# Folding a layer norm of a layer norm into one, and moving a residual add from GpSimd to ScalarE

## The chip, the cores and the metric

The kernel runs on one core of a Trainium2 chip. The metric is the time of one execution in device microseconds; the median of three runs stands for a kernel.

## What is computed

The reference has three parts: a convolutional token tower, a sparse attention over the 80 channels of each batch element, and a mixture of experts. Cut to what the change touches:

```python
def _layernorm(x, axis=-1, eps=1e-05):
    m = jnp.mean(x, axis=axis, keepdims=True)
    v = jnp.var(x, axis=axis, keepdims=True)
    return (x - m) / jnp.sqrt(v + eps)

h = _L0_tok_ref(x, ...)                       # (64, 80, 512)
h = h + _L0_attn_ref(_layernorm(h), ...)      # inside: xn = LN(x) * gamma + beta, ..., return x + out
h = h + _L0_ffn_ref(_layernorm(h), ...)
```

So attention normalises a tensor that is already normalised (xn is the layer norm of xa = LN(h)), and its residual is h + xa + out. gamma and beta are applied later, when xn has been transposed.

## The kernel before, in words

The kernel is written with one instruction list for each engine and semaphores between them; the order of the work is written out by hand. `tokens_and_attention` (lines 36 to 704) makes the first two parts, `experts` (from line 707) the third. The first is a loop of 64 steps, one for each batch element, with three stages under way at once: a step does the convolution tower of element b, the pair network that scores pairs of channels for element p = b - 1, and the attention itself for element a = b - 2. `schedule` (line 172) unrolls two steps, loops over pairs of steps, and unrolls the last two.

In a step TensorE (PE) runs four convolution layers (`layer`, lines 292 to 305). A layer's product goes to PSUM tile Y; ScalarE (ACT) takes a tanh of one half (`gate`, L443), VectorE (DVE) multiplies (L578) and adds the residual (L581), and ACT copies the new x to the places from which the next layer reads (`top_copy`, L449 and L451). Between the layers PE does eight chunks of the pair network (L328): DVE makes differences `pair` (L591; in a step four passes over 800 elements and two over 1600), ACT applies a relu (L456), PE multiplies, ACT applies a second relu (L463).

The tail of the step holds the normalisation. PE makes the tower's output (L380), ACT writes it as `h` [80 x 512] (L503). DVE then does: statistics of h (L597), aggregation (L600), variance plus epsilon (`veps`, L602); GpSimd (POOL) raises it to the power -1/2 (L267); DVE makes `xa` (L682), statistics of xa, aggregation, veps; POOL the second power; DVE makes `xn` (L691). Between the first veps and xa DVE copies a part of x (L679) that the next layer 0 needs. On PE the tail is: last chunk, `start` (L282), `third` (L341), the first half of layer 0 of the next element (L299), `turn`, the transposes of xn (L317 to L320), the second half of layer 0 (L304), and the output product of attention (L393). ACT scales and shifts the transposed xn (L521). PE multiplies it by W1 at the head of the next step (L348), ACT copies the product to `hT` (L472), and DVE's differences read hT. After xn DVE adds the attention's output to `hx` = h + xa (L697) and the sum is stored.

hx is made by POOL (L263) in the next step, after the first of the difference passes (L262 waits on diff_done). It has two slots in turn, and is read at L697 a step later. ACT's list at the head of a step is: gate(0), hT, `absolute` (L412), one `condition` (L420), top_copy(0), the relus of pair. SyncE issues the transfers; none of them is in the change.

Of the kernel before, what the change touches and what calls it, by code (L numbers as in the profile page):

```python
# [8 lines left out]
ALU = mybir.AluOpType  # L9
ACT = mybir.ActivationFunctionType  # L10
# [3 lines left out]
LN_EPS = 1e-5  # L14
# [14 lines left out]
def at_least(eng, sem, value):  # L29

    if isinstance(value, int) and value <= 0:
        return
    eng.wait_ge(sem, value)


def tokens_and_attention(nc, t, later=()):

    B, CC, T = t["xT"].shape[0] - 2, *t["xT"].shape[1:]
    L, S = t["conv_w"].shape[1], t["tok_w"].shape[1]
    D = 2 * T  # L40
# [8 lines left out]
    NCH = S // CH  # L49
# [3 lines left out]
    with ExitStack() as ctx:  # L53
        def sb(name, shape, dt=F32):
            return ctx.enter_context(nc.sbuf_tensor(name, shape, dt))
# [4 lines left out]
        def sem(name):  # L60
            return ctx.enter_context(nc.semaphore(name))
# [26 lines left out]
        minus_half = sb("minus_half", [128, 1])  # L88
# [9 lines left out]
        gated = sb("gated", [128, D])  # L98

        h = sb("h", [S, D])  # L100
        xa = sb("xa", [S, D])
        hx = sb("hx", [S, 2, D])
        xn = sb("xn", [S, D])
        stats = sb("stats", [S, 2, 6])
        mv = sb("mv", [S, 2, 2])
        turn = sb("turn", [1, 1])
        veps = sb("veps", [S, 2])
        rstd = sb("rstd", [S, 2])

        xnT = sb("xnT", [128, KD, S])  # L110
        hT = sb("hT", [128, S])
# [43 lines left out]
        abs_done, abs1_done, recip_done, soft_done = sem("abs_done"), sem("abs1_done"), sem("recip_done"), sem("soft_done")  # L155
        th_done, gated_done = sem("th_done"), sem("gated_done")
        h_done, ln_chain, veps_done, rstd_done = sem("h_done"), sem("ln_chain"), sem("veps_done"), sem("rstd_done")
        xa_done, xn_done, hx_done = sem("xa_done"), sem("xn_done"), sem("hx_done")
        xnT_psum, xnT_done, hT_psum, hT_done = sem("xnT_psum"), sem("xnT_done"), sem("hT_psum"), sem("hT_done")
        qkv_psum, qkv_done = sem("qkv_psum"), sem("qkv_done")  # L160
        diff_done, pair_done, z_done, r2_done, w3_done = sem("diff_done"), sem("pair_done"), sem("z_done"), sem("r2_done"), sem("w3_done")
# [5 lines left out]
        h1_done = sem("h1_done")  # L167
# [4 lines left out]
        def schedule(eng, step, start):  # L172

            start(0, 0)
            step(0, 0, True, False, False)
            step(0, 1, True, True, False)
            with eng.Fori(1, B // 2) as n:
                step(n, 0, True, True, True)  # L180
                step(n, 1, True, True, True)
            step(B // 2, 0, False, True, True)
            step(B // 2, 1, False, False, True)
# [53 lines left out]
        @block.gpsimd  # L237
        def _(pool):
            pool.iota(key_no[:, :], [[1, 1]], base=0, channel_multiplier=1,
                      allow_small_or_imprecise_dtypes=True).then_inc(consts, 1)  # L240
            pool.wait_ge(zeros_set, 1)
            pool.wait_ge(consts, 1)
            pool.affine_select(out=ident[:, :], in_=ident[:, :], compare_op=ALU.not_equal, fill=1.0,
                               base=0, pattern=[[-1, 128]], channel_multiplier=1).then_inc(consts, 1)
            pool.affine_select(out=off_diag[:, :], in_=off_diag[:, :], compare_op=ALU.not_equal, fill=0.0,
                               base=0, pattern=[[-1, S]], channel_multiplier=1).then_inc(consts, 1)

            pool.wait_ge(tok_w_in, 16 * 5)
            pool.tensor_scalar(bn_rstd[:, :], bn_var, BN_EPS, None, ALU.add).then_inc(const_chain, 1)
            pool.wait_ge(const_chain, 1)  # L250
            pool.tensor_tensor(bn_rstd[:, :], bn_rstd[:, :], minus_half[:, :], ALU.pow).then_inc(const_chain, 1)

            def step(n, o, tok, prs, att):
                b, e = 2 * n + o, o % 2
                if att:
                    a = b - 2
                    pool.wait_ge(sim_back, 64 * a + 64)
                    if not tok:
                        pool.wait_ge(idx_done, a)
                    pool.tensor_tensor(sim[:, :], sim_in[:, :], off_diag[:, :], ALU.mult).then_inc(sim_done, 1)  # L260
                if prs:
                    pool.wait_ge(diff_done, NCH * (b - 1) + 1)  # L262
                    pool.tensor_tensor(hx[:, 1 - e, :], h[:, :], xa[:, :], ALU.add).then_inc(hx_done, 1)  # L263
                if tok:
                    for k in range(2):
                        pool.wait_ge(veps_done, 2 * b + k + 1)
                        pool.tensor_tensor(rstd[:, k:k + 1], veps[:, k:k + 1], minus_half[0:S, :],  # L267
                                           ALU.pow).then_inc(rstd_done, 1)
            schedule(pool, step, lambda n, o: None)


# [134 lines left out]
        def _(act):  # L406
# [3 lines left out]
            def absolute(n, o):  # L410
                act.wait_ge(cond_done, 2 * n + o + 1)
                act.activation(cabs[:, :], C[:, :], ACT.Abs).then_inc(abs_done, 1)  # L412
# [23 lines left out]
            def step(n, o, tok, prs, att):  # L436
                b, p, a = 2 * n + o, 2 * n + o - 1, 2 * n + o - 2
                e = o % 2

                def gate(l):  # L440
                    if tok:
                        act.wait_ge(conv_done, L * b + l + 1)
                        act.activation(th[CC:, :], Y[0:CC, 0:D], ACT.Tanh, bias=gate_b[:, l:l + 1],  # L443
                                       scale=0.5).then_inc(th_done, 1)
# [14 lines left out]
                def relu(c):  # L459
                    if prs:  # L460
                        act.wait_ge(z_done, NCH * p + c + 1)
                        at_least(act, w3_done, 2 * p - 1 + c // 4)
                        act.activation(r2[:, c, :], Z[c % 2][:, 0:CW], ACT.Relu, bias=b2).then_inc(r2_done, 1)  # L463
# [6 lines left out]
                if prs:  # L470
                    act.wait_ge(hT_psum, p + 1)
                    act.activation(hT[:, :], X[:, KD * S:KD * S + S], ACT.Copy).then_inc(hT_done, 1)  # L472
                if tok:
                    absolute(n, o + 1)
                    condition(n, o, [L - 1])
# [24 lines left out]
                if tok:  # L500
                    act.wait_ge(tok_done, b + 1)
                    at_least(act, hx_done, b)
                    act.activation(h[:, :], C[0:S, 0:D], ACT.Identity, bias=tok_b).then_inc(h_done, 1)  # L503
                relu(7)
                if tok:
# [12 lines left out]
                if tok:  # L518
                    act.wait_ge(xnT_psum, b + 1)
                    for k in range(KD):  # L520
                        ins = act.activation(xnT[:, k, :], X[:, S * k:S * k + S], ACT.Identity,  # L521
                                             bias=beta[:, k:k + 1], scale=gamma[:, k:k + 1])
                    ins.then_inc(xnT_done, 1)
            def first(n, o):
                absolute(n, o)
                condition(n, o, range(L - 1))
                for part in ("top", "bottom", "fifth"):
                    upsampled(n, o, part)
            schedule(act, step, first)


        @block.vector
        def _(dve):
# [36 lines left out]
            def step(n, o, tok, prs, att):  # L570
                b, p, a = 2 * n + o, 2 * n + o - 1, 2 * n + o - 2
                e = o % 2
# [20 lines left out]
                                      hT[:, :].unsqueeze(1).to_broadcast(shape),  # L593
                                      ALU.subtract).then_inc(diff_done, hi - lo)

                def stats_of(k, src):
                    dve.bn_stats(stats[:, k, :], src).then_inc(ln_chain, 1)  # L597

                def variance(k):
                    dve.bn_aggr(mv[:, k, :], stats[:, k, :]).then_inc(ln_chain, 1)  # L600
                    dve.wait_ge(ln_chain, 4 * b + 2 * k + 2)
                    dve.tensor_scalar(veps[:, k:k + 1], mv[:, k, 1:2], LN_EPS, None, ALU.add).then_inc(veps_done, 1)  # L602

                conv_out(0)
                if prs:
                    dve.wait_ge(hT_done, p + 1)
# [63 lines left out]
                                      pinv[:, :].unsqueeze(2).to_broadcast([S, NH, HD]), ALU.mult).then_inc(ao_done, 1)  # L670
                if tok:
                    dve.wait_ge(h_done, b + 1)
                    stats_of(0, h[:, :])
                if tok:
                    dve.wait_ge(ln_chain, 4 * b + 1)
                    dve.memset(turn[:, :], 0.0)
                    variance(0)
                    dve.wait_ge(x_top, 5 * b + 6)
                    dve.tensor_copy(xc[0:CC, 1 - e, 0, 0:D - 2], xs[0:CC, 4:2 + D]).then_inc(xc_top, 1)  # L679
                    dve.wait_ge(rstd_done, 2 * b + 1)  # L680
                    at_least(dve, hx_done, b)
                    dve.tensor_scalar(xa[:, :], h[:, :], mv[:, 0, 0:1], rstd[:, 0:1], ALU.subtract,  # L682
                                      ALU.mult).then_inc(xa_done, 1)
                    dve.wait_ge(xa_done, b + 1)
                    stats_of(1, xa[:, :])
                    dve.wait_ge(ln_chain, 4 * b + 3)
                    dve.memset(turn[:, :], 0.0)
                    variance(1)
                    dve.wait_ge(rstd_done, 2 * b + 2)
                    at_least(dve, xnT_psum, b)  # L690
                    dve.tensor_scalar(xn[:, :], xa[:, :], mv[:, 1, 0:1], rstd[:, 1:2], ALU.subtract,  # L691
                                      ALU.mult).then_inc(xn_done, 1)
                if att:
                    dve.wait_ge(wo_done, a + 1)
                    dve.wait_ge(hx_done, a + 1)
# [894 lines left out]
```

## Time and profile before

| | us |
|---|---|
| median of 3 runs | 3666.41 |
| lowest, highest | 3655.08, 3670.32 |
| span of the profiled execution | 3651.6 |

The profiled execution's own time is not listed apart from the three runs; its span lies 3.5 us under the lowest of them. The span reaches from the first to the last instruction. "Granted clock" is the share of full speed (2.4 GHz) that TensorE was allowed; the other level is 1.2 GHz. A row of the order of time gives an instruction's start, its duration and, in brackets, how long its engine sat idle before it and which instruction ended that. PEld is TensorE's loading of weights, which overlaps its products.

### The profile page before, as it was taken

The numbers are of one execution on the slowest core, as the hardware profiler recorded it, in microseconds if no ns is written. First come the engines' busy times: TensorE is split into PE (matmuls) and PEld (weight loads), VectorE is DVE, ScalarE is ACT, GpSimd is POOL, SyncE is SP. The second block draws the span as 40 slices with busy tenths as digits, with TensorE's granted clock in tenths as the row PEclk, the third lists the DMA queues.
The fourth block names the chain that finished last, engine by engine and source line by source line (L and its number), as shares of the span: only waits on it lengthen the run. The fifth ranks groups of instructions, "written<-read, shape, count | busy, mean of one in ns | idle before, by whom it ended". The sixth has DMA issues, their size and how long they took to land. (4 is left out here: it accounts for less than half of the span.)

```text
span 3651.6 us, 45741 instructions
## 1 busy us (share of the span) xinstructions
PE 3219.3 (88%) x13030; PEld 1778.7 (49%) x13031; DVE 2368.6 (65%) x4108; ACT 1940.5 (53%) x3163; POOL 480.2 (13%) x706
## 2 busy tenths in 40 slices
PE   6888888888888888888888888669999989999998
PEld 2333333333333333333333333666555568888886
DVE  4878878788888888878788788563332224334334
ACT  4777767777777777777777777111332211111111
POOL 0101101011010010110101101112222202111111
PEclk8989989999999999999999999558999999999999
DMA  4000000000000000000000000522443322212211
GB/s 127 21 17 20 22 15 22 17 20 20 17 22 19 18 20 18 20 19 17 22 16 20 20 17 21 169 70 84 135 130 111 103 81 84 90 58 74 99 58 46
DMA packets 105814, 180.55 MB, mean 49 GB/s; under 512 B 28954, under 2 KB 42603, under 8 KB 105260
## 3 DMA queue, kind: packets, MB, share of 16 engines
q1 hardware_dynamic: 92332, 135.96, 11.6%
q0 software_dynamic: 13440, 44.05, 3.8%
q8 instruction: 24, 0.39, 0.0%
q14 instruction: 18, 0.15, 0.0%
HBM read 112.17 MB, written 67.80 MB: 49 GB/s over the span
## 5 line engine op out<-in xcount | busy, mean ns | idle before, releaser
L299 PE MATMUL Y<-xs,conv_w 128*128 128x512 f32 x1028 | 555.7, 666 | 141.5 <-ACT xs L449 127.7
L591 DVE TENSOR_TENSOR pair<-hT 128x800 f32<-128x800 f32 (+1 forms) x384 | 546.8, 1451 | 4.3 <-ACT hT L472 0.4
L328 PE MATMUL Z<-pair,w 128*64 128x400 f32 x2048 | 451.5, 542 | 91.6 <-ACT pair L456 91.6
L456 ACT ACTIVATE pair<-pair,vectors 128x800 f32<-128x800 f32 (+1 forms) x384 | 445.7, 1176 | 2.7 <-DVE pair L591 1.1
L299 PEld LDWEIGHTS Y<-xs,conv_w 128*128 128x128 f32 x1028 | 189.3, 205 | 451.9 <-ACT xs L449 232.2
L1424 ACT ACTIVATE region<-ffn_GU 128x512 f32<-128x512 f32 x80 | 47.9, 599 | 534.3 <-PE ffn_GU L1372 485.0
L463 ACT ACTIVATE r<-Z,vectors 128x400 f32<-128x400 f32 x512 | 289.9, 591 | 54.9 <-PE Z L328 45.4
L328 PEld LDWEIGHTS Z<-pair,w 128*64 128x64 f32 x2048 | 115.7, 139 | 399.5 <-ACT pair L456 231.4
L1459 DVE TENSOR_TENSOR ffn_hid_lo<-region,ffn_hid_hi 128x512 fp32r<-128x512 f32 x80 | 55.3, 692 | 374.0 <-ACT ffn_hid_hi L1434 374.0
L267 POOL TENSOR_TENSOR rstd<-veps,minus_half 80x1 f32<-80x1 f32 x128 | 72.5, 567 | 1600.2 <-DVE veps L602 1600.2
L449 ACT ACTIVATE xs<-xs 64x512 f32<-64x512 f32 x256 | 161.0, 629 | 223.1 <-DVE xs L581 220.0
L304 PE MATMUL Y<-xc,conv_w 128*128 128x512 f32 x514 | 267.3, 601 | 0.0
L1193 PE MATMUL ffn_RGU<-region,ffn_x_T 128*128 x704 | 257.8, 489 | 1.5 <-ACT ffn_x_T L1217 1.5
L1370 PE MATMUL ffn_GU<-ffn_x_hi,ffn_w_hi 128*128 128x512 f32 x640 | 253.5, 396 | 1.4 <-DVE ffn_x_lo L1442 1.4
L1371 PE MATMUL ffn_GU<-ffn_x_lo,ffn_w_hi 128*128 128x512 f32 x640 | 253.3, 396 | 0.0
L1372 PE MATMUL ffn_GU<-ffn_x_hi,ffn_w_lo 128*128 128x512 f32 x640 | 253.3, 396 | 0.0
L560 DVE RECIPROCAL cabs<-cabs 128x256 f32<-128x256 f32 x130 | 227.7, 1752 | 4.2
L578 DVE SCALAR_TENSOR_TENSOR gated<-th,Y 64x512 f32<-64x512 f32 x256 | 177.0, 691 | 74.9 <-ACT th L443 69.0
L443 ACT ACTIVATE th<-Y,gate_b 64x512 f32<-64x512 f32 x256 | 174.5, 682 | 59.5 <-PE Y L304 54.8
L420 ACT ACTIVATE xc<-soft,vectors 64x512 f32<-64x512 f32 x259 | 186.0, 718 | 11.1 <-DVE soft L567 4.6
L697 DVE TENSOR_TENSOR h<-G,hx 80x512 f32<-80x512 f32 x64 | 43.9, 687 | 214.5 <-PE G L393 214.5
L581 DVE SCALAR_TENSOR_TENSOR xs<-gated,xs 64x512 f32<-64x512 f32 x256 | 176.9, 691 | 8.7
(193 smaller groups left out, 5449.9 us busy)
## 6 DMA issues: line engine op xcount, KB each, us to landing
y_d<-ffn_y SPq DMA_DIRECT2D x88, 256.0 KB, 2.5
sim_d<-sim_rows SPq DMA_DIRECT2D x64, 200.0 KB, 1.9
idx_all<-idx_d SPq DMA_DIRECT2D x64, 200.0 KB, 2.7
h_d<-h SPq DMA_DIRECT2D x64, 160.0 KB, 2.0
ffn_h_in<-h_d SPq DMA_DIRECT2D x40, 256.0 KB, 2.8
xn_d<-ffn_xn SPq DMA_DIRECT2D x40, 256.0 KB, 2.1
region<-xn_d SPq DMA_DIRECT2D x10, 1024.0 KB, 9.5
region<-h_d SPq DMA_DIRECT2D x10, 1024.0 KB, 11.7
```

The costliest lines, as they stand in the source:

```text
L299: pe.matmul(Y[:, 0:D], conv_w[:, l, m, :], xs[:, 2 * m:2 * m + D], start=(m == 0), stop=False)
L304: pe.matmul(Y[:, 0:D], conv_w[:, l, 2, :], xc[:, e, l, :], start=False, stop=True).then_inc(conv_done, 1)
L328: mm = pe.matmul(Z[c % 2][PG * m:PG * m + PG, 0:CW], w2[:, :], pair[:, c, :, HALF * m:HALF * m + HALF], start=True, stop=True)
L420: act.activation(xc[CC:, e, l, :].rearrange("p (t s) -> p t s", s=2), soft[q, l // 2, :].unsqueeze(2).to_broadcast([CC, T, 2]), ACT.Identi ...
L456: act.activation(pair[:, lo:hi, :, :], pair[:, lo:hi, :, :], ACT.Relu, bias=b1).then_inc(pair_done, hi - lo)
L463: act.activation(r2[:, c, :], Z[c % 2][:, 0:CW], ACT.Relu, bias=b2).then_inc(r2_done, 1)
L560: dve.reciprocal(cabs[:, q], cabs[:, q]).then_inc(recip_done, 1)
L591: dve.tensor_tensor(pair[:, lo:hi, :, :].rearrange("p c i j -> p (c i) j"), hT[:, CH * lo:CH * hi].unsqueeze(2).to_broadcast(shape), hT[:, ...
L1193: mm = pe.matmul(GU[q][:, 0:2 * I], xT[:, q, k, :], eg_w[:, k, bass.ds(e, 1), :].squeeze(1), start=(k == 0), stop=(k == KD - 1))
L1370: pe.matmul(out, a_hi, b_hi, start=first, stop=False)
L1371: pe.matmul(out, a_hi, b_lo, start=False, stop=False)
L1372: return pe.matmul(out, a_lo, b_hi, start=False, stop=final)
```

## The change

The statistics of xa follow from those of h: its mean is 0 and its variance v / (v + eps). So xn = (h - m) / sqrt(v (1 + eps) + eps^2), with one pass over h; two columns of veps (v + eps, and v (1 + eps) + eps^2) go to POOL in one power. xa is not made any more. h + xa becomes h (1 + r) - m r, with r the first column of the power, in one ACT pass with a scale (`hx_scale`) and a bias (`hx_shift`) for each row, which DVE makes after xn. The pass stands in ACT's list right after the copy of hT.

```diff
@@ -98,14 +98,15 @@
         gated = sb("gated", [128, D])
 
         h = sb("h", [S, D])
-        xa = sb("xa", [S, D])
         hx = sb("hx", [S, 2, D])
         xn = sb("xn", [S, D])
-        stats = sb("stats", [S, 2, 6])
-        mv = sb("mv", [S, 2, 2])
+        stats = sb("stats", [S, 6])
+        mv = sb("mv", [S, 2])
         turn = sb("turn", [1, 1])
         veps = sb("veps", [S, 2])
         rstd = sb("rstd", [S, 2])
+        hx_scale = sb("hx_scale", [S, 1])
+        hx_shift = sb("hx_shift", [S, 1])
 
         xnT = sb("xnT", [128, KD, S])
         hT = sb("hT", [128, S])
@@ -258,14 +259,10 @@
                     if not tok:
                         pool.wait_ge(idx_done, a)
                     pool.tensor_tensor(sim[:, :], sim_in[:, :], off_diag[:, :], ALU.mult).then_inc(sim_done, 1)
-                if prs:
-                    pool.wait_ge(diff_done, NCH * (b - 1) + 1)
-                    pool.tensor_tensor(hx[:, 1 - e, :], h[:, :], xa[:, :], ALU.add).then_inc(hx_done, 1)
                 if tok:
-                    for k in range(2):
-                        pool.wait_ge(veps_done, 2 * b + k + 1)
-                        pool.tensor_tensor(rstd[:, k:k + 1], veps[:, k:k + 1], minus_half[0:S, :],
-                                           ALU.pow).then_inc(rstd_done, 1)
+                    pool.wait_ge(veps_done, 2 * b + 2)
+                    pool.tensor_tensor(rstd[:, :], veps[:, :], minus_half[0:S, :].to_broadcast([S, 2]),
+                                       ALU.pow).then_inc(rstd_done, 1)
             schedule(pool, step, lambda n, o: None)
 
 
@@ -470,6 +469,11 @@
                 if prs:
                     act.wait_ge(hT_psum, p + 1)
                     act.activation(hT[:, :], X[:, KD * S:KD * S + S], ACT.Copy).then_inc(hT_done, 1)
+                if prs:
+                    act.wait_ge(coef_done, 2 * p + 2)
+                    at_least(act, h1_done, p - 1)
+                    act.activation(hx[:, p_slot, :], h[:, :], ACT.Identity, bias=hx_shift[:, :],
+                                   scale=hx_scale[:, :]).then_inc(hx_done, 1)
                 if tok:
                     absolute(n, o + 1)
                     condition(n, o, [L - 1])
@@ -500,6 +504,7 @@
                 if tok:
                     act.wait_ge(tok_done, b + 1)
                     at_least(act, hx_done, b)
+                    at_least(act, xn_done, b)
                     act.activation(h[:, :], C[0:S, 0:D], ACT.Identity, bias=tok_b).then_inc(h_done, 1)
                 relu(7)
                 if tok:
@@ -592,14 +597,6 @@
                                       hT[:, CH * lo:CH * hi].unsqueeze(2).to_broadcast(shape),
                                       hT[:, :].unsqueeze(1).to_broadcast(shape),
                                       ALU.subtract).then_inc(diff_done, hi - lo)
-
-                def stats_of(k, src):
-                    dve.bn_stats(stats[:, k, :], src).then_inc(ln_chain, 1)
-
-                def variance(k):
-                    dve.bn_aggr(mv[:, k, :], stats[:, k, :]).then_inc(ln_chain, 1)
-                    dve.wait_ge(ln_chain, 4 * b + 2 * k + 2)
-                    dve.tensor_scalar(veps[:, k:k + 1], mv[:, k, 1:2], LN_EPS, None, ALU.add).then_inc(veps_done, 1)
 
                 conv_out(0)
                 if prs:
@@ -670,26 +667,24 @@
                                       pinv[:, :].unsqueeze(2).to_broadcast([S, NH, HD]), ALU.mult).then_inc(ao_done, 1)
                 if tok:
                     dve.wait_ge(h_done, b + 1)
-                    stats_of(0, h[:, :])
-                if tok:
-                    dve.wait_ge(ln_chain, 4 * b + 1)
+                    dve.bn_stats(stats[:, :], h[:, :]).then_inc(ln_chain, 1)
+                    dve.wait_ge(ln_chain, 2 * b + 1)
                     dve.memset(turn[:, :], 0.0)
-                    variance(0)
+                    dve.bn_aggr(mv[:, :], stats[:, :]).then_inc(ln_chain, 1)
+                    dve.wait_ge(ln_chain, 2 * b + 2)
+                    dve.tensor_scalar(veps[:, 0:1], mv[:, 1:2], LN_EPS, None, ALU.add).then_inc(veps_done, 1)
+                    dve.tensor_scalar(veps[:, 1:2], mv[:, 1:2], 1.0 + LN_EPS, LN_EPS * LN_EPS, ALU.mult,
+                                      ALU.add).then_inc(veps_done, 1)
                     dve.wait_ge(x_top, 5 * b + 6)
                     dve.tensor_copy(xc[0:CC, 1 - e, 0, 0:D - 2], xs[0:CC, 4:2 + D]).then_inc(xc_top, 1)
-                    dve.wait_ge(rstd_done, 2 * b + 1)
+                    dve.wait_ge(rstd_done, b + 1)
+                    at_least(dve, xnT_psum, b)
+                    dve.tensor_scalar(xn[:, :], h[:, :], mv[:, 0:1], rstd[:, 1:2], ALU.subtract,
+                                      ALU.mult).then_inc(xn_done, 1)
                     at_least(dve, hx_done, b)
-                    dve.tensor_scalar(xa[:, :], h[:, :], mv[:, 0, 0:1], rstd[:, 0:1], ALU.subtract,
-                                      ALU.mult).then_inc(xa_done, 1)
-                    dve.wait_ge(xa_done, b + 1)
-                    stats_of(1, xa[:, :])
-                    dve.wait_ge(ln_chain, 4 * b + 3)
-                    dve.memset(turn[:, :], 0.0)
-                    variance(1)
-                    dve.wait_ge(rstd_done, 2 * b + 2)
-                    at_least(dve, xnT_psum, b)
-                    dve.tensor_scalar(xn[:, :], xa[:, :], mv[:, 1, 0:1], rstd[:, 1:2], ALU.subtract,
-                                      ALU.mult).then_inc(xn_done, 1)
+                    dve.tensor_scalar(hx_scale[:, :], rstd[:, 0:1], 1.0, None, ALU.add).then_inc(coef_done, 1)
+                    dve.tensor_scalar(hx_shift[:, :], rstd[:, 0:1], mv[:, 0:1], -1.0, ALU.mult,
+                                      ALU.mult).then_inc(coef_done, 1)
                 if att:
                     dve.wait_ge(wo_done, a + 1)
                     dve.wait_ge(hx_done, a + 1)
```

(The declarations that are left out replace xa by hx_scale and hx_shift and the semaphore xa_done by coef_done.)

## Rows read from the trace of the kernel before

**Rows 1.** The page, part 1: engine, busy us (share of span) x instructions.
```profile
PE 3219.3 (88%) x13030; PEld 1778.7 (49%) x13031; DVE 2368.6 (65%) x4108; ACT 1940.5 (53%) x3163; POOL 480.2 (13%) x706
```

**Rows 2.** One line's view (L691, xn): duration, first and last start, who waited.
```profile
L691 DVE TENSOR_SCALAR xn<-xa,mv,rstd x64: 541/542/544, 61.1 to 2263.8; 80x512 f32<-80x512 f32 x64
...
  PEld X L319: 40.0, 32
  PE X L319: 13.5, 31
```

**Rows 3.** Windows, four steps: length, busy us of each engine (instructions), granted clock, DMA.
```profile
1210.65:1247.52 36.87, 32.36 (x123) 13.91 (x125) 28.33 (x48) 26.07 (x41) 3.40 (x4) 0.87 0.06 18
1247.52:1283.05 35.53, 30.93 (x123) 13.34 (x125) 28.63 (x48) 26.07 (x41) 3.40 (x4) 0.91 0.07 19
1283.05:1316.55 33.50, 28.20 (x123) 12.24 (x125) 28.73 (x48) 26.07 (x41) 3.56 (x4) 1.00 0.06 20
1316.55:1350.32 33.77, 28.59 (x123) 12.30 (x125) 29.00 (x48) 26.07 (x41) 3.48 (x4) 0.99 0.06 20
```

**Rows 4.** Timeline, full-clock tail: start, duration (us), instruction, [idle before <-releaser].
```profile
1285.67 0.54 DVE L682 TENSOR_SCALAR xa<-h,mv,rstd 80x512 f32<-80x512 f32 x1
...
1286.18 1.98 PE L299 MATMUL Y<-xs,conv_w 128*128 128x512 f32 x4 [0.19 <-ACT xs L433]
...
1286.24 0.69 DVE L597 BATCH_NORM_STATS2 stats<-xa 80x6 f32<-80x512 f32 x1
...
1287.18 0.15 DVE L602 TENSOR_SCALAR veps<-mv 80x1 f32<-80x1 f32 x1
...
1287.99 0.54 DVE L691 TENSOR_SCALAR xn<-xa,mv,rstd 80x512 f32<-80x512 f32 x1 [0.66 <-POOL rstd L267]
...
1288.59 0.49 PE L319 MATMUL X<-ident,xn 80*128 80x80 f32 x4 [0.43 <-DVE xn L691]
...
1290.89 0.69 DVE L697 TENSOR_TENSOR h<-G,hx 80x512 f32<-80x512 f32 x1 [2.35 <-PE G L393]
```

**Rows 5.** Timeline, the tail of a low-clock step: the first weights for the transposes.
```profile
1254.66 0.14 PEld L319 LDWEIGHTS X<-ident,xn 80*128 80x128 f32 x1 [0.24 <-issue]
```

**Rows 6.** Timeline, the head of the step that follows rows 4.
```profile
1291.74 0.24 ACT L472 ACTIVATE hT<-X 128x80 f32<-128x80 f32 x1 [0.56 <-PE X L348]
...
1291.87 0.59 ACT L412 ACTIVATE cabs<-C 128x512 f32<-128x512 f32 x1
1292.33 0.69 DVE L581 SCALAR_TENSOR_TENSOR xs<-gated,xs 64x512 f32<-64x512 f32 x1
...
1293.05 3.91 DVE L591 TENSOR_TENSOR pair<-hT 128x800 f32<-128x800 f32 x3
1293.23 0.63 ACT L449 ACTIVATE xs<-xs 64x512 f32<-64x512 f32 x1
...
1296.79 0.68 ACT L443 ACTIVATE th<-Y,gate_b 64x512 f32<-64x512 f32 x1 [0.58 <-PE Y L304]
...
1298.78 0.69 DVE L578 SCALAR_TENSOR_TENSOR gated<-th,Y 64x512 f32<-64x512 f32 x1
```

**Rows 7.** Lines' views of L591 (1292 to 1298 us) and L263 (whole run): ns min/median/max.
```profile
L591 DVE TENSOR_TENSOR pair<-hT x4: 968/1003/2062, 1293.1 to 1297.4; 128x800 f32<-128x800 f32 x4
...
L263 POOL TENSOR_TENSOR hx<-h,xa x64: 1946/1955/2024, 67.6 to 2269.8; 80x512 f32<-80x512 f32 x64
```

**Rows 8.** Groups by line, 400 to 2400 us: busy us, mean ns, idle before.
```profile
L521 ACT ACTIVATE xnT<-X,vectors 128x80 f32<-128x80 f32 x216 | 72.7, 417 | 57.2 <-PE X L319 57.2
...
L472 ACT ACTIVATE hT<-X 128x80 f32<-128x80 f32 x54 | 12.8, 238 | 30.9 <-PE X L348 30.9
```

**Rows 9.** Timeline, around layer 3 of a step.
```profile
1238.92 0.63 ACT L449 ACTIVATE xs<-xs 64x512 f32<-64x512 f32 x1 [3.02 <-DVE xs L581]
...
1239.61 1.98 PE L299 MATMUL Y<-xs,conv_w 128*128 128x512 f32 x4 [0.95 <-ACT xs L449]
...
1243.41 0.68 ACT L443 ACTIVATE th<-Y,gate_b 64x512 f32<-64x512 f32 x1
```

More of the change, by code:

```diff
@@ L157, in tokens_and_attention @@
         h_done, ln_chain, veps_done, rstd_done = sem("h_done"), sem("ln_chain"), sem("veps_done"), sem("rstd_done")
-        xa_done, xn_done, hx_done = sem("xa_done"), sem("xn_done"), sem("hx_done")
+        coef_done, xn_done, hx_done = sem("coef_done"), sem("xn_done"), sem("hx_done")
         xnT_psum, xnT_done, hT_psum, hT_done = sem("xnT_psum"), sem("xnT_done"), sem("hT_psum"), sem("hT_done")
@@ L438, in step @@
                 e = o % 2
+                p_slot = (e + 1) % 2
                 def gate(l):
```

## The prediction

> **What bounds the kernel now.** Vector Engine (DVE), ScalarE (ACT), TensorE (PE) and GpSimd (POOL) are told apart first on the page: PE is busy 3219 us of the 3651.6 us span, DVE 2369, ACT 1941, POOL 480 [rows 1]. No engine is full, so the share says little, and the stage has to be read. The normalisation sits in the token and attention loop: its last multiply runs 64 times from 61.1 to 2263.8 us, so a step takes (2263.8 - 61.1) / 63 = 34.96 us [rows 2]. What comes after 2300 us is not touched.
>
> Second, the view by windows, cut at four steps in a row [rows 3]. The reader is to see that DVE and ACT have the same work in each (some 28.7 and 26.07 us) and that the steps still take 36.87, 35.53, 33.50 and 33.77 us: the granted clock of TensorE, at 0.87 and 0.91 in the first two, at 1.00 and 0.99 in the others, makes the difference. A step with a stretch at the low level (1.2 GHz) costs 36.20 - 33.64 = 2.57 us more.
>
> Third, the order of time in the tail of a full-clock step, where the removed work stands [rows 4]. PE starts the first half of layer 0 at 1286.18 and ends it at 1288.16; the transposes of xn come next in its list and start at 1288.59, idle 0.43 us for xn. xn itself waited for POOL's second power. So here the normalisation ends the wait, by 0.43 us and no more. Over the run PE waited 13.5 us in 31 steps for it [rows 2], the same 0.43 us each. In a low-clock step PE comes to the transposes' weights from its own work, and the view names nothing of DVE as the releaser ("issue") [rows 5]: there the normalisation is hidden.
>
> Fourth, the head of the step [rows 6]. From the residual add at 1290.89 [rows 4] to the attention work DVE has no idle time; ACT, after copying hT, goes through abs, the condition and the copy of x (L449), on which PE's next layer waits. Both are close: x is ready for L449 at 1292.33 + 0.69 = 1293.02 and ACT comes to it at 1293.23. The layer's tanh (L443) ends at 1296.79 + 0.68 = 1297.47, DVE's use of it (L578) starts at 1298.78: 1.31 us later. There DVE ends last.
>
> **The change, part by part.** *Chain to xn.* Between the start of xa (1285.67) and that of xn (1287.99) lie 2.32 us [rows 4]: xa itself (0.54), the second statistics (0.69), their aggregation, a memset, the second veps (0.15) and the wait for the second power (0.66). All of it goes; a veps (0.15) comes in ahead of the one power. xn takes xa's place and ends at 1285.67 + 0.15 + 0.54 = 1286.36, not at 1288.53. PE can use it only at 1288.16: worth **0.43 us in a full-clock step, nothing in a low-clock one**, 13.5 us together. PE's own layer is late next.
>
> *The power on 80x2 instead of 80x1.* The wait for one column was 0.66 us [rows 4]; POOL's dearest row here is 1.96 us for 80x512 [rows 7]. Lower end 0.66, upper 1.96, taken at 0.66 as two columns are next to one. Even the upper end makes xn end by 1286.36 + 1.30 = 1287.66, still ahead of PE's 1288.16; a cheaper power gains nothing either, as xn is hidden by then.
>
> *Scale and shift, two 80x1 operations on DVE*, some 0.15 us each, between xn and the residual add. Behind xn DVE idles 2.35 us for PE [rows 4]: nothing; without that cover 0.3 us a step. Their wait on hx_done concerns the pass of the step before, long over; likewise the new wait on xn_done ahead of ACT's h.
>
> *POOL's add goes.* It lasts 1.955 us and starts inside the three difference passes of DVE [rows 7]. In the step shown these passes take 3.91 us together [rows 6], the shortest of the four 800-wide passes 968 ns, the middle 1003, the longest 2062 [rows 7]: the one beside POOL's add is longer by 2.06 - 0.97 = 1.09 us. I take all of it as a gift to DVE: upper end 1.09, lower end 0 if something else makes that pass long. No other row offers such a cause: the four passes have one shape and one set of operands. POOL's wait on diff_done goes with the add, so the power no longer queues behind it. The Trainium skill ("SBUF — State Buffer", Who interferes with whom) says that a DVE operation with two SBUF inputs and a GpSimd operation that reads SBUF block one another for the whole instruction; by that the price would be 1.96 us. The row, with 1.09, decides; the cap below makes the sum the same.
>
> *The pass on ACT* comes right behind the hT copy, ahead of abs, condition, L449 and the relus of pair, which all move back. The trace has no 80x512 ACT operation from SBUF with both a scale and a bias per row. A 64x512 copy (L449) takes 0.63 us [rows 6]; the two row operands cost 417 - 238 = 179 ns at 128x80 [rows 8]; together 0.81. Abs starts 0.13 us after hT, whose copy lasts 0.24 [rows 6], so successors overlap by 0.11. Lower end 0.63 - 0.11 = 0.52 (row operands free), upper 0.84 (no overlap, and a hand-over of 0.03 as between the end of L581 at 1293.02 and DVE's next start at 1293.05), taken **0.70**, the copy with both operands and the overlap, since the pass has the form of the dearer row. It needs the residual add of the step before in order to reuse its slot: that ends at 1290.89 + 0.69 = 1291.58 [rows 4], the pass could start at 1291.87; both follow the same PE work, so no new wait.
>
> *What these two make of the step.* L449 has only 0.21 us of slack, so PE's layer and the tanh come 0.70 us later counted from hT, and the slack of 1.31 us at L578 shrinks to 0.61. DVE would like to be 1.09 us early, and now waits for the tanh: it gains 0.61 less 0.03 of hand-over, **0.58 us a step**, and idles some 0.5 us there. With 0.52 on ACT it would be 0.76, with 0.84 it would be 0.44. ACT is late until the L449 ahead of layer 3, where it waits 3.02 us for DVE [rows 9], and that absorbs it. PE, 0.70 late with its chunk ahead of layer 3, has 0.95 us of idle time there, and loses 0.70 + 0.58 - 0.95 = 0.33; layer 3's product is next read by a tanh that starts without any wait for PE [rows 9]: nothing.
>
> **Sum.** 63 steps x 0.58 = 36.5, plus 13.5: 50.0 us. With the bounds of ACT: 41 to 61. The profiled span is 3651.6 us; its time with what lies around it is not listed apart, and the lowest time, 3655.1, leaves 3.5 us for that. By this the profiled execution would take 3655 - 50 = 3605, and the median of 3666.4, 0.3% above, 3666.4 - 50.0 = **3616 us**.
>
> **The clock, and the rivals.** The sum holds with as many low-clock steps as now: 32, the 31 others being those where PE waited for xn [rows 2]. The change moves work by fractions of a microsecond and so where the lows fall. A low-clock step will stand 2.57 + 0.43 = 3.0 us above another. The clock decides between the first four cases:
>
> Main case, 26 to 38 low steps: 3598 to 3634 us. Chance 0.48. For it: what PE does in the tail before the clock falls is not edited.
>
> Fewer low steps, some 20: 3616 - 12 x 3.0 = 3580. PE idles less, as DVE, on which it waits, does less. The Trainium skill ("TensorE: Matmul & The Clock Gate", Part 1) says that activity lifts the clock and idle time lowers it; by that rule this case follows. Against it: the edit takes out idle time at the head of the step and 0.43 us behind the place where the clock has already fallen. Chance 0.18.
>
> More low steps, 39 to 54, the shorter step meeting the low oftener: 3637 to 3682. Chance 0.21, a quarter of it still faster by over 0.5%.
>
> **The slower side**: nearly every step goes low, from 55 on (23 more x 3.0 = 69 against 50, 19 us up: above 0.5%); with all 64, 3616 + 96 = 3712 us. For it: a low step is followed by another in two of the four steps shown [rows 3]; against: full-clock steps always came back. Chance 0.07.
>
> The change not doing what it says: the long difference pass stays at 2.06 us, and only the 13.5 us are left: 3653, as the ACT pass fits into the 1.31 us. Chance 0.06, since the POOL add is the only thing beside it.
>
> **Numbers.** A measurement of this kernel can tell some 0.5% (18 us) from no change. Faster: 0.48 + 0.18 + 0.05 = 0.71; slower 0.07; the same 0.22. The range takes in the main case, most of both clock cases and the stay of the long pass: 3575 to 3658.
>
> **What would show it.** Right: POOL busy falls by 64 x 1.96 = 125 us; no 800-wide difference pass of some 2 us; PE never waits for xn; DVE waits about 0.5 us more a step for the tanh at the second layer; full-clock steps of some 33.5 - 1.0 = 32.5 us. Wrong: a difference pass still at 2 us (then not POOL), DVE not waiting at L578 and full-clock steps under 32.3 (ACT cheaper), L449 more than 0.9 us later (ACT dearer), or low-clock steps outside 26 to 38, which moves the time by 3 us each.

## The result, and the profile after

The changed kernel took 3542.3 us (median of 4 runs, 3528.9 to 3578.5) against 3668.4 (3655.1 to 3671.6): ratio 0.967, interval 0.962 to 0.973. It is faster, as forecast, but by 126 us where 50 were predicted, and below the stated range. The profiled execution took 3542.5 us with a span of 3539.5 (before: 3651.6).

The page's busy row answers to [rows 1]:

```profile
PE 3148.7 (89%) x13030; PEld 1764.5 (50%) x13031; DVE 2219.8 (63%) x3980; ACT 1985.3 (56%) x3227; POOL 341.9 (10%) x578
```

POOL lost 138 us (its adds made 125), DVE 149, ACT gained 45. The view by windows, cut at ACT's writes of h as in [rows 3] (length, busy us by engine, granted clock, DMA):

```profile
348.24:384.62 36.38, 32.31 (x123) 14.02 (x125) 25.96 (x46) 26.80 (x43) 1.04 (x2) 0.87 0.06 18
...
1614.42:1649.18 34.76, 30.70 (x123) 13.28 (x125) 26.10 (x46) 26.80 (x42) 1.04 (x2) 0.91 0.06 19
1649.18:1681.47 32.29, 28.03 (x123) 12.39 (x125) 26.46 (x46) 26.77 (x42) 1.56 (x2) 1.00 0.07 21
1681.47:1713.77 32.30, 27.92 (x123) 12.32 (x125) 26.45 (x46) 26.81 (x43) 1.48 (x2) 1.00 0.07 21
```

A full-clock step takes 32.29 us where it took 33.50 to 33.52; a low-clock one 34.7 to 36.4 (before: 35.4 to 36.9). The low steps have to be counted as well. With the whole loop cut into its 63 steps, 33 steps had a granted clock under 0.95 before, and 17 have it now. From the first write of h to the last the loop went from 2202.6 to 2087.9 us, 114.7 less. At full clock throughout it would have gone from 63 x 33.52 to 63 x 32.29: **77.5 us are the step itself, the other 37.2 are fewer and other low-clock steps**. (The profiled execution before was faster than the median of its kernel, so the loops differ by 115 us and the medians by 126.)

The order of time of one full-clock step answers to [rows 4] and [rows 6]. Its tail:

```profile
1226.06 0.69 POOL L264 TENSOR_TENSOR rstd<-veps,minus_half 80x2 f32<-80x2 f32 x1 [23.74 <-DVE veps L676]
...
1226.78 0.54 DVE L682 TENSOR_SCALAR xn<-h,mv,rstd 80x512 f32<-80x512 f32 x1 [0.20 <-POOL rstd L264]
...
1227.16 1.98 PE L296 MATMUL Y<-xs,conv_w 128*128 128x512 f32 x4 [0.18 <-ACT xs L430]
...
1227.24 0.14 DVE L685 TENSOR_SCALAR hx_scale<-rstd 80x1 f32<-80x1 f32 x1
1227.30 0.20 DVE L686 TENSOR_SCALAR hx_shift<-rstd,mv 80x1 f32<-80x1 f32 x1
...
1228.98 0.44 PE L316 MATMUL X<-ident,xn 80*128 80x80 f32 x4
...
1231.22 0.69 DVE L692 TENSOR_TENSOR h<-G,hx 80x512 f32<-80x512 f32 x1 [3.72 <-PE G L390]
```

xn ends at 1227.32, PE's layer is still running, and PE starts the transposes at 1228.98 out of its own list, 4.94 us after h (1224.04) instead of 5.54. The two coefficient operations lie in DVE's wait of 3.72 us. Its head:

```profile
1232.07 0.24 ACT L471 ACTIVATE hT<-X 128x80 f32<-128x80 f32 x1 [0.56 <-PE X L345]
1232.25 0.81 ACT L475 ACTIVATE hx<-h,hx_shift,hx_scale 80x512 f32<-80x512 f32 x1
...
1232.97 0.57 ACT L409 ACTIVATE cabs<-C 128x512 f32<-128x512 f32 x1
1233.38 2.95 DVE L596 TENSOR_TENSOR pair<-hT 128x800 f32<-128x800 f32 x3
...
1234.31 0.63 ACT L448 ACTIVATE xs<-xs 64x512 f32<-64x512 f32 x1
...
1237.87 0.68 ACT L442 ACTIVATE th<-Y,gate_b 64x512 f32<-64x512 f32 x1 [0.58 <-PE Y L301]
...
1238.58 0.69 DVE L583 SCALAR_TENSOR_TENSOR gated<-th,Y 64x512 f32<-64x512 f32 x1 [0.46 <-ACT th L442]
```

The three difference passes take 2.95 us, not 3.91; the pass on ACT lasts 0.81 us and puts L448 (L449 before) at 2.24 us after hT, before 1.49; DVE, early, waits 0.46 us for the tanh. The four 800-wide passes of this step, after [rows 7]:

```profile
L596 DVE TENSOR_TENSOR pair<-hT x4: 970/986/1142, 1233.4 to 1236.8; 128x800 f32<-128x800 f32 x4
```

None is near 2 us any more.

### The profile page after: what moved, and what is told of

It is laid out like the page before. It is cut to its first block and busy times, and to the rows that moved or that the text cites. A ratio compares the mean times of both kernels' runs of the same rounds, so it can differ in the third digit from the quotient of the medians.

```text
span 3539.5 us, 45425 instructions
## 1 busy us (share of the span) xinstructions
PE 3148.7 (89%) x13030; PEld 1764.5 (50%) x13031; DVE 2219.8 (63%) x3980; ACT 1985.3 (56%) x3227; POOL 341.9 (10%) x578
## 5 line engine op out<-in xcount | busy, mean ns | idle before, releaser
L296 PE MATMUL Y<-xs,conv_w 128*128 128x512 f32 x1028 | 537.8, 648 | 128.2 <-ACT xs L448 112.4
L325 PE MATMUL Z<-pair,w 128*64 128x400 f32 x2048 | 439.7, 529 | 91.3 <-ACT pair L455 91.3
L596 DVE TENSOR_TENSOR pair<-hT 128x800 f32<-128x800 f32 (+1 forms) x384 | 481.5, 1281 | 4.3 <-ACT hT L471 0.4
L583 DVE SCALAR_TENSOR_TENSOR gated<-th,Y 64x512 f32<-64x512 f32 x256 | 177.1, 692 | 105.8 <-ACT th L442 101.9
L448 ACT ACTIVATE xs<-xs 64x512 f32<-64x512 f32 x256 | 161.0, 629 | 141.9 <-DVE xs L586 138.8
L264 POOL TENSOR_TENSOR rstd<-veps,minus_half 80x2 f32<-80x2 f32 x64 | 45.1, 704 | 1576.0 <-DVE veps L676 1576.0
L1220 ACT ACTIVATE ffn_h_T<-ffn_RHP 96x256 f32<-96x256 f32 x88 | 33.4, 380 | 277.0 <-PE ffn_RHP L1177 277.0
```

The costliest lines, as they stand in the source:

```text
L296: pe.matmul(Y[:, 0:D], conv_w[:, l, m, :], xs[:, 2 * m:2 * m + D], start=(m == 0), stop=False)
L325: mm = pe.matmul(Z[c % 2][PG * m:PG * m + PG, 0:CW], w2[:, :], pair[:, c, :, HALF * m:HALF * m + HALF], start=True, stop=True)
L596: dve.tensor_tensor(pair[:, lo:hi, :, :].rearrange("p c i j -> p (c i) j"), hT[:, CH * lo:CH * hi].unsqueeze(2).to_broadcast(shape), hT[:, ...
```

## The experiments

"Filled" means with three products on TensorE that nobody reads, described below. A median is over 4 to 10 executions; a ratio is to the kernel before as timed beside it, where its median was 3659 to 3668 us. "Full step" is the median of the profiled steps with a granted clock of 1.00, "low" the number of the 63 steps under 0.95; both are of one profiled execution. How firm the number of lows is, the times of the other executions tell: they lie within 10 us for the fold alone and 4 us for the late pass, but within 50 us for the changed kernel, some 16 lows at 3.1 us each (35.39 us, the mean of its low steps, less 32.29).

| kernel | full step, us | low | median, us | ratio to before (interval) |
|---|---|---|---|---|
| before | 33.52 | 33 | 3666 | |
| after | 32.29 | 17 | 3542 | 0.967 (0.962 to 0.973) |
| fold only | 32.96 | 40 | 3661 | 0.9986 (0.9974 to 0.9999) |
| ScalarE pass only | 32.92 | 34 | 3616 | 0.987 (0.985 to 0.989) |
| before, filled | 33.52 | 1 | 3562 | 0.972 (0.969 to 0.974) |
| after, filled | 32.29 | 1 | 3486 | 0.951 (0.949 to 0.953) |
| fold only, filled | 32.97 | 1 | 3526 | 0.962 (0.959 to 0.964) |
| pass only, filled | 32.94 | 0 | 3525 | 0.961 (0.959 to 0.964) |
| after, pass late | 31.93 | 38 | 3595 | 0.982 (0.981 to 0.984) |
| after, pass late, filled | 31.87 | 1 | 3458.5 | 0.945 (0.943 to 0.946) |
| after, 0.4 us more on DVE | 32.82 | 32 | 3611 | 0.987 (0.985 to 0.989) |
| after, filled at the head | 32.29 | 24 | 3542 | 0.967 (0.965 to 0.969) |

**The fold alone** (edit against the changed kernel).

```diff
+                    pool.wait_ge(coef_done, b)
+                    pool.wait_ge(diff_done, NCH * (b - 1) + 1)
+                    pool.tensor_tensor(hx[:, 1 - e, :], h[:, :], xa[:, :], ALU.add).then_inc(hx_done, 1)
...
-                    act.activation(hx[:, p_slot, :], h[:, :], ACT.Identity, bias=hx_shift[:, :],
-                                   scale=hx_scale[:, :]).then_inc(hx_done, 1)
...
+                    dve.tensor_scalar(xa[:, :], h[:, :], mv[:, 0:1], rstd[:, 0:1], ALU.subtract,
+                                      ALU.mult).then_inc(coef_done, 1)
```

> The fold alone: one normalisation to xn, but xa is still made (after xn, off the path) and GpSimd still adds h + xa beside the difference passes. Theory (both parts act on their own path, each worth what its wait was): the transposes start about 0.6 us earlier in a full-clock step (5.54 to 4.94 us after h), so such a step goes from 33.50 to about 32.9 us; the long difference pass stays at 2.06 us; a low-clock step stays within 0.2 us. Rival (only GpSimd's add mattered): full-clock step stays at 33.5. On the clock: the theory that low-clock steps depend on where a step falls gives no direction for their number; the rival that they come from TensorE's idle time gives a number between 33 and 17, as a part of the idle time goes.

Windows of its profile, and its line's view of the difference passes (four of 800 and two of 1600 elements, one step; the last number of 968/1421/2059 ns is the longest):

```profile
963.08:996.39 33.31, 28.45 (x123) 12.39 (x125) 28.12 (x45) 26.07 (x42) 3.37 (x3) 0.99 0.07 20
996.39:1031.76 35.37, 30.77 (x123) 13.20 (x125) 27.48 (x45) 26.07 (x41) 3.73 (x3) 0.91 0.06 19
1031.76:1065.43 33.67, 28.84 (x123) 12.38 (x125) 28.48 (x46) 26.08 (x42) 3.30 (x3) 0.98 0.06 20
1065.43:1102.28 36.85, 32.36 (x123) 13.63 (x125) 27.31 (x44) 26.06 (x41) 3.00 (x3) 0.87 0.06 18
1102.28:1139.14 36.86, 32.36 (x123) 13.99 (x125) 27.30 (x45) 26.07 (x42) 3.00 (x3) 0.87 0.06 18
```

```profile
L594 DVE TENSOR_TENSOR pair<-hT x6: 968/1421/2059, 1151.2 to 1162.9; 128x800 f32<-128x800 f32 x4, 128x1600 f32<-128x1600 f32 x2
```

The full-clock step fell by 0.56 us and the long pass stayed (2.06 us; a 1600-wide one takes 1.82), as the theory has it. The time hardly fell (3661 us): 40 steps run at the low clock. Only 3 steps are at full clock throughout here; the filled fold below has 62. A step that is better by itself gave nothing, because the lows took it back. The rival on the clock (a number between 33 and 17) is out.

**The ScalarE pass alone** (edit against the kernel before).

```diff
-                    pool.tensor_tensor(hx[:, 1 - e, :], h[:, :], xa[:, :], ALU.add).then_inc(hx_done, 1)
...
+                    act.activation(hx[:, (e + 1) % 2, :], h[:, :], ACT.Identity, bias=hx_shift[:, :],
+                                   scale=hx_scale[:, :]).then_inc(hx_done, 1)
...
+                    dve.tensor_scalar(hx_scale[:, :], rstd[:, 0:1], 1.0, None, ALU.add).then_inc(coef_done, 1)
+                    dve.tensor_scalar(hx_shift[:, :], rstd[:, 0:1], mv[:, 0, 0:1], -1.0, ALU.mult,
+                                      ALU.mult).then_inc(coef_done, 1)
```

> The ScalarE pass alone: both normalisations stay, h + xa is made by ScalarE with a scale and a bias for each row, GpSimd's add is gone. Theory: no difference pass of 2 us, VectorE waits about 0.45 us a step for the tanh of the second layer, the transposes start 5.54 us after h as before; full-clock step 33.50 - 0.56 = 32.95 us, low-clock steps shorter by about 0.5. Together with the fold alone the two gains add to about 1.2 us. Rival (the pass on ScalarE costs what GpSimd's add gave back): full-clock step 33.5. Number of low-clock steps: as for the fold alone.

DVE's waits for the tanh, in the view of L583 over the whole run (us, times):

```profile
L583 DVE SCALAR_TENSOR_TENSOR gated<-th,Y x256: 691/692/693, 30.2 to 2214.9; 64x512 f32<-64x512 f32 x128
...
  ACT th L442: 103.7, 133
```

Before they were 69.0 us, 69 times: one wait a step more, as forecast. Full-clock step 32.92, low steps 34: of the 50 us gained, 63 x 0.60 = 38 are the step at full clock, and the number of lows hardly changed. The profiled loop itself went down by 40 us.

**Both kernels with TensorE kept at work in the tail.** Three products that nobody reads, in idle time ahead of the upsampling:

```diff
+                        for _ in range(3):
+                            pe.matmul(X[:, 400:512], w1[:, 0, :], wqkv[:, 0, 0:112], start=True, stop=True)
                     pe.wait_ge(gated_done, L * b + L)
                     upsample(n, o + 1)
```

> The kernel before, with three products nobody reads (128x112, all 128 rows) put on TensorE in its idle time of 0.93 us ahead of the upsampling, where the clock falls. Theory (the clock falls because of what TensorE does in the tail, and the low-clock steps are the difference between 33.5 and 35.0 us a step): no low-clock steps in the loop, every step about 33.5 us, span about 3652 - 62 x 1.5 = 3558 us. Rival (the lows come from elsewhere or the products delay the tail): low-clock steps stay, time within 1% of before.

> The changed kernel with the same three products. Theory: no low-clock steps, every step about 32.3 us, span about 3540 - 62 x 0.84 = 3487 us; against the filled kernel before the change is then worth 64 x 1.2 = 75 us, about 2.1%, and the rest of the 126 us measured is the change in the number of low-clock steps. Rival (the change itself is worth 2 us a step): the gap between the two filled kernels stays at 110 us or more.

Two windows of the filled kernel before, then two of the filled changed kernel:

```profile
692.08:725.57 33.49, 29.05 (x129) 12.98 (x131) 28.73 (x48) 26.07 (x41) 3.47 (x4) 1.00 0.06 20
725.57:759.06 33.49, 29.17 (x129) 13.05 (x131) 28.72 (x48) 26.07 (x41) 3.63 (x4) 1.00 0.06 20
```

```profile
669.71:702.02 32.31, 28.70 (x129) 13.07 (x131) 26.46 (x46) 26.82 (x43) 1.39 (x2) 1.00 0.07 21
702.02:734.29 32.27, 28.81 (x129) 13.13 (x131) 26.44 (x46) 26.79 (x43) 1.57 (x2) 1.00 0.07 21
```

The lows are gone from the loop but for its first step, in both, and the times came within 4 and 1 us of those worked out from full-clock steps. The change by itself is worth 3561.8 - 3486.2 = 75.6 us. So the 126 us hold 76 us of change; the other 50 came by way of the clock.

> The fold alone, with the three products that keep TensorE's clock up in the tail. Theory (the fold is worth what TensorE waited for xn, in every step once all are at full clock): all steps about 32.98 us, 3562 - 62 x 0.54 = 3528 us. Rival (the single full-clock step seen in the fold alone was no typical one): 3562 us.

> The ScalarE pass alone, with the same three products. Theory: all steps about 32.92 us, 3562 - 62 x 0.60 = 3525 us; with the fold's 34 us the two add up to 71 of the 76 us between the filled kernels. Rival (the two parts need one another): clearly less than 71 together.

With the lows out of the way the fold is worth 36.0 us and the pass 36.5, together 72.5 of 75.6: two gains that add within 3 us, on two paths. (These two ran on another chip than the filled pair; the median of the kernel before was 3666 to 3667 us on both.)

**The same products elsewhere.** They stand ahead of the second layer, in the 1.66 us that TensorE idles there, and write to the tile W:

```diff
+                if tok and prs:
+                    for _ in range(3):
+                        pe.matmul(W[:, 400:512], w1[:, 0, :], wqkv[:, 0, 0:112], start=True, stop=True)
                 conv_layer(1)
```

> The changed kernel with the same three products, but at the head of the step, in TensorE's idle time of 1.66 us ahead of the second layer. Theory (the clock falls because of the tail alone): low-clock steps remain, time within the scatter of the changed kernel, 3529 to 3578 us. Rival (any work in idle time keeps the clock up): no low-clock steps, 3487 us.

```profile
936.93:971.68 34.75, 31.37 (x129) 14.09 (x131) 26.18 (x46) 26.78 (x42) 1.04 (x2) 0.91 0.06 19
971.68:1003.99 32.31, 28.56 (x129) 13.12 (x131) 26.44 (x46) 26.82 (x42) 1.46 (x2) 1.00 0.07 21
...
1165.73:1200.46 34.73, 31.32 (x129) 14.04 (x131) 26.17 (x46) 26.83 (x42) 1.04 (x2) 0.91 0.06 19
```

24 low steps remain (in an execution of 3563.9 us, the longest of its five) and the median is that of the changed kernel. The idle gaps ahead of the tail's two small products, 0.69 and 0.33 us, stayed as they were. So it is TensorE's work in the tail that decides, not its idle time at large. The products in the tail both fill an idle gap there and use 128 rows beside products of 64; which of the two holds the clock no run separates.

**A longer step.** To the changed kernel is added one memset on DVE, 392 ns in the trace, ahead of the first 1600-wide difference pass:

```diff
+                if prs:
+                    dve.memset(pad[:, :], 0.0)
                 diff(4, 6)
```

> The changed kernel with one memset of 128x400 more on VectorE ahead of its first 1600-wide difference pass, about 0.4 us where VectorE sets the pace; the tail is untouched. Theory (the number of low-clock steps follows from where the steps fall, and so from their length, not from how much TensorE idles): full-clock step 32.7 us, and a number of low-clock steps that differs from 18 by more than 5 in either direction, so that the time moves by far more, or less, than 63 x 0.4 = 25 us. Rival (low-clock steps follow TensorE's idle time): nearly the same number, some 18 to 24, time 25 to 45 us longer.

```profile
906.08:939.04 32.96, 28.12 (x123) 12.33 (x125) 26.98 (x47) 26.81 (x43) 1.61 (x2) 0.99 0.07 20
939.04:974.38 35.34, 30.86 (x123) 13.35 (x125) 26.54 (x47) 26.76 (x42) 1.05 (x2) 0.91 0.06 19
974.38:1007.38 33.00, 28.16 (x123) 12.33 (x125) 27.01 (x47) 26.81 (x42) 1.45 (x2) 0.99 0.06 20
```

The full-clock step grew by 0.53 us, and the number of lows from 17 to 32, every second step at the place shown: 69 us for a delay worth 33. The tail was not edited.

**The pass at another place.** In the changed kernel it moves behind the third tanh, ahead of the copy of x for layer 3:

```diff
-                    act.activation(hx[:, p_slot, :], h[:, :], ACT.Identity, bias=hx_shift[:, :],
-                                   scale=hx_scale[:, :]).then_inc(hx_done, 1)
...
                 gate(2)
...
+                    act.activation(hx[:, p_slot, :], h[:, :], ACT.Identity, bias=hx_shift[:, :],
+                                   scale=hx_scale[:, :]).then_inc(hx_done, 1)
                 top_copy(2)
```

> The changed kernel with the ScalarE pass moved from behind the hT copy to just ahead of the copy of x for layer 3 (behind the third tanh), where ScalarE idles 1.76 us. Theory (at its first place the pass delays the copy of x, the layer and its tanh, and caps the gain of the removed GpSimd add at 0.6 of 1.09 us): VectorE no longer waits for the tanh of the second layer (0.46 us a step), full-clock step 32.29 - 0.46 = 31.83 us. Rival (VectorE's wait is not due to the pass): full-clock step stays 32.3. The number of low-clock steps is not forecast; each counts about 2.5 to 4 us.

```profile
1002.35:1037.35 35.00, 31.44 (x123) 13.25 (x125) 26.82 (x47) 26.88 (x43) 1.86 (x2) 0.89 0.06 19
1037.35:1072.77 35.42, 31.94 (x123) 13.63 (x125) 25.61 (x45) 26.88 (x42) 1.04 (x2) 0.88 0.06 19
...
1140.75:1172.75 32.00, 28.22 (x123) 12.38 (x125) 26.57 (x46) 26.89 (x42) 1.39 (x2) 0.99 0.07 21
```

```profile
L583 DVE SCALAR_TENSOR_TENSOR gated<-th,Y x256: 691/692/693, 30.2 to 2193.3; 64x512 f32<-64x512 f32 x128
...
  ACT th L442: 73.3, 71
```

DVE's extra wait is gone and the full-clock step is 0.36 us shorter (0.42 in the filled pair below), near the 0.46 forecast. Yet the kernel is 52 us slower than the change, with 38 low steps: a shorter step with less idle time on TensorE and twice the lows.

> The late pass together with the three products nobody reads in TensorE's idle time ahead of the upsampling. Theory: no low-clock steps, all steps 31.83 us, span 3487 - 62 x 0.46 = 3458 us, the fastest version. Rival: as the filled changed kernel, 3487 us.

```profile
629.89:661.77 31.88, 28.95 (x129) 13.13 (x131) 26.44 (x46) 26.89 (x42) 1.42 (x2) 1.00 0.07 21
661.77:693.64 31.87, 28.83 (x129) 13.06 (x131) 26.44 (x46) 26.89 (x42) 1.45 (x2) 1.00 0.07 21
```

3458.5 us, the fastest version, 5.5% under before: late pass and steady clock together. From before to here a full-clock step lost 33.52 - 31.87 = 1.65 us. That is about the 0.55 us of the fold and the whole 1.09 us that the prediction took for the removed add.

## Why the prediction was wrong, point by point

**Right.** The chain to xn: xn came 2.2 us earlier and only a part counted. The power on two columns took 0.69 instead of 0.55 us and cost nothing. The coefficients cost nothing. The long difference pass was POOL's doing: it went with the add, and stayed where the add stayed. The pass on ACT (0.81 us, 0.75 of it felt at the copy of x, predicted 0.70) capped the gain: from hT to the next step's h the step gained 1.23 - 0.65 = 0.58 us, the predicted 0.58 (by medians of the full-clock steps; 0.55 in the two steps shown). The late pass shows that cap. The price of 1.09 and not 1.96 us for the add also stands in the order of time before: the add runs from 1294.16 to 1296.12, and its start lies in the second difference pass, which kept its length; only the third, from 1294.91, grew to 2.06 us.

**A term mis-sized.** The tail was to give 0.43 us in a full-clock step; the transposes moved by 0.60 and hT by 0.65. I took 1288.16, where the modelled record of PE's layer ends, as the time at which PE is free [rows 4]. The next product starts 1.82 us after the layer's start, not 1.98 (1227.16 to 1228.98 above). That is 0.17 us a step, 5 to 11 us in all.

**The step that failed.** "The sum holds with as many low-clock steps as now." The gain by step was about as summed: 30 full-clock steps x 1.23 and 33 low ones x 0.5 to 0.64 (36.87 to 36.38; their means 36.03 to 35.39) make 53 to 58 us against the 50 predicted, and the filled pair gives 76 for a loop without lows. What failed is the number of lows, which went from 33 (the prediction counted 32) to 17: 16 x 3.1 = 50 us of the 115 by which the loop got shorter, a term that the sum put at nothing because the tail was not edited. The price of one low step was right, 3.1 against 3.0. The case "some 20" stood at 0.18 with 3580 us, and the range cut it off at 3575, although each low step was known to count 3 us. That the lows went down and not up was luck for the direction: the fold alone, a better step too, had 40 and gained 0.1%.

**The reason given for that rival was wrong as well.** It had TensorE's shorter idle time lift the clock, by the rule of the Trainium skill ("TensorE: Matmul & The Clock Gate", Part 1). Within the tail the rule agrees with the runs: products added there removed the lows. As a forecast from TensorE's idle time over the whole step it failed: the fold alone and the late pass shorten the step for the same work of TensorE, so that it idles less, and have 40 and 38 lows. By the length of the full-clock step, the unfilled kernels have these lows: 31.93 us 38, 32.29 us 17, 32.82 us 32, 32.92 us 34, 32.96 us 40, 33.52 us 33. A step 0.4 us shorter and one 0.5 us longer both double them. What the rows show before a fall, in the changed kernel (order of time on PE, then windows around the fall at 1613.4 us):

```profile
1611.61 1.13 PE L286 MATMUL Y<-enc,up_w 64*128 64x256 f32 x4 [0.68 <-DVE gated L583]
1613.07 1.31 PE L377 MATMUL C<-xs,tok_w 64*80 64x512 f32 x2 [0.33 <-ACT xs L448]
```

```profile
1606.00:1613.40 7.40, 6.39 (x23) 2.42 (x20) 6.58 (x11) 6.17 (x10) 0.00 (x0) 1.00 0.00 0
1613.50:1620.20 6.70, 6.70 (x20) 2.28 (x19) 3.63 (x13) 3.66 (x7) 0.69 (x1) 0.52 0.00 0
1620.30:1627.00 6.70, 5.89 (x28) 3.49 (x26) 2.83 (x4) 5.50 (x11) 0.35 (x1) 0.98 0.19 59
```

The clock falls to 1.2 GHz around the small 64-row products of the tail, between idle gaps of 0.68 and 0.33 us, in some steps and not in others with the same gaps (0.69 and 0.33 us ahead of 1221.46 and 1222.92, in a step at 1.00). I infer, and no run shows directly, that the place of a step in time decides which. Two edits that leave the tail's products alone change the number from 17 to 32 and to 38. And from 699 to 2072 us of the changed kernel the low steps come at every seventh write of h, 228.7 to 228.8 us apart (such as 1385.65, 1614.42, 1843.22). What a step's place is measured against, no row shows: that stays open, and so the number of lows can't be worked out ahead from these views.

## What to carry to other kernels

Split a step's time by granted clock first, and forecast the full-clock step and the number of low-clock steps apart: the first can be worked out to 0.2 us, the second was 17 to 40 for edits that never touched TensorE's products where the clock falls. When two versions are compared, put a little unread work where TensorE's clock falls, in both: that tells what an edit is worth, and here it was itself worth 105 us on the kernel before. When an add moves from GpSimd to ScalarE, ask both what VectorE gets back and who stands behind the new pass in ScalarE's list.

## What the runs showed of the hardware that was not expected

Three products of 128 rows in the tail, 0.92 us of TensorE's time a step, took the low clock out of the whole loop but for its first step; at the head of the step they left 24 lows. Kernels filled in the tail scattered by 1 to 9 us between runs, the changed kernel without them by 50.
